# Four items in step in two unrolled rounds, with biases folded through weights, in a four-layer cross-attention kernel

### What is the reference?

```python
def _attn(x, ctx, wq, wk, wv, wo, bo, dq, dk, dv, dw):
    ...
    sim = jnp.einsum('bhid,bhjd->bhij', _fq(q, dq, 128.0, 8), _fq(k, dk, 128.0, 8)) * SCALE
    attn = jax.nn.softmax(sim, axis=-1)
    out = jnp.einsum('bhij,bhjd->bhid', _fq(attn, dw, 0.0, 8), _fq(v, dv, 128.0, 8))
    out = out.transpose(0, 2, 1, 3).reshape(b, n, D)
    return out @ wo + bo
```

### Which lines change?

`LANES` goes from 2 to 4, the loops are unrolled in Python (two rounds of four items), and each lane has one PSUM bank; where a stage needs more, it borrows a quarter of the RING (`aux`). The chains of the four lanes are issued step by step in turn (`lockstep`); keys and values of the context are made for four items at once. The betas of the norms and the value biases go through the weights once, during the recurrence, and are added as one vector (`FOLDS`, `DERIVED`); output weights are centred on the chip ahead of use, so that a norm's centred input is the sum of two matmuls. In the quantised attentions 1/sum is split into three bf16 parts on VectorE (`split`), spread by bf16 matmuls, and the division by the step is folded in the ones that make the sums. In the quantised self-attention scores and exponentials of one half of the heads (RING slot 0) are issued between the spreads, products and output matmuls of the halves before (slot 1).

```diff
-LANES = 2
-PAIRS = B // LANES
+LANES = 4
+QUADS = B // LANES
...
+def lockstep(chains):
+
+    live = list(chains)
+    while live:
+        live = [g for g in live if next(g, DONE) is not DONE]
...
+def long_levels(e, a):
+
+    e.self_keys(0)
+    for l in range(LANES):
+        e.rows(a, l, a.row_groups[:2])
+        if l:
+            e.turn(a, l - 1)
+        if l + 1 < LANES:
+            e.self_keys(l + 1)
+        e.rows(a, l, a.row_groups[2:])
+    halves = 2 * LANES
+    for k in range(halves + 2):
+        live, last, older = k < halves, 0 < k <= halves, k >= 2
+        if live:
+            e.block(a, k, 0)
+            if k == 0:
+                e.turn(a, LANES - 1)
+        if last:
+            e.half_den(a, k - 1, 1)
+            e.invert(a, k - 1)
+        if live:
+            e.block(a, k, 1)
+        if older:
+            e.convert(a, k - 2)
+        if live:
+            e.block(a, k, 2)
+        if last:
+            e.spread(a, k - 1, 0)
+        if live:
+            e.half_den(a, k, 0)
+        if older:
+            e.outs(a, k - 2)
+        if last:
+            e.spread(a, k - 1, 1)
+        if live:
+            e.block(a, k, 3)
...
+def other_layers(e, quad):
+
+    lockstep(each(e.to_l1))
+    short_attention(e, A_L1)
+    lockstep(each(e.to_a1))
+    long_levels(e, A_A1)
+    lockstep(each(e.to_a2) + [e.context(A_A2, quad)])
...
+            def centered(l, weight, *more):
+                dst = bank(l, "scaled")
+                last = mm(dst[:, 0:S], f["center"], x(l), start=True, stop=weight is None)
+                if weight is not None:
+                    last = mm(dst[:, 0:S], weight, ON[:, l, :], start=False, stop=True)
+                last.then_inc(*sig["center"].one(l))
+                return dst
...
+            def block_(a, k, g):
+                l, h = divmod(k, 2)
+                if g == 0 and h == 0:
+                    pe.wait_ge(*sig["mt"].next("pe", l))
+                r = ring("exp", l, 0)
+                scores(a, l, 4 * h + g, r).then_inc(*sig["cols"].one(l))
...
+            def spread(a, k, ch):
+                l, h = divmod(k, 2)
+                if ch == 0:
+                    pe.wait_ge(*sig["split"].next("pe", l))
+                r = ring("quantised", l, 1)
+                for i in range(4):
+                    last = mm(r[:, i * S:i * S + S], pick[:, 2 * i + ch, :], SPLIT[:, k % 4, :], start=True, stop=True)
+                last.then_inc(*sig["spread"].one(l))
...
+            def split(l, k):
+
+
+                dve.wait_ge(*sig["inverse"].next("dve", l))
+                whole = RS[:, k, :]
+                v.tensor_copy(TOP[:, :], whole).then_inc(*sig["top"].one(l))
...
+            def spread(a, k, ch):
+                l = k // 2
+                dve.wait_ge(*sig["spread"].next("dve", l))
+                to = LEVEL_BYTES[2 if ch else k % 2]
...
+                if ch:
+                    dve.wait_ge(*sig["quantised"].last())
+                    v.tensor_copy(LEVELS[1][:, :], to[:, :]).then_inc(*sig["levels1"].one(l))
...
-            with dve.Fori(0, PAIRS) as i:
-                s = sig["main"]
-                new_pair("main", i)
...
+            for q in range(QUADS):
+                quad[0] = q
+                other_layers(e, q)
```

More of the change, by code:

```diff
@@ L109 @@
 SLOT_PARTS = [(a, b) for a in range(2) for b in range(2)]
-C_LOADS = 4 + 2 * len(SLOT_PARTS)
+C_LOADS = 5 + 2 * len(SLOT_PARTS)
 W_LOADS = 2 + 2 * len(SLOT_PARTS)
[L114 to L153, removed]
@@ L156, in feed_both @@
[L156 to L197, removed]
+X_LOADS = 6
@@ new lines, with each, short_attention @@
+DONE = object()
+ALL = LANES
+def lockstep(chains):
+    live = list(chains)
+    while live:
+        live = [g for g in live if next(g, DONE) is not DONE]
+def each(to):
+    return [to(l) for l in range(LANES)]
+def short_attention(e, a):
+    for l in range(LANES):
+        e.rows(a, l, a.row_groups)
+        if l:
+            e.turn(a, l - 1)
+    for l in range(LANES):
+        for c in range(a.chunks):
+            e.cols(a, l, c)
+            if c == 0 and l == 0:
+                e.turn(a, LANES - 1)
+            if c == 0 and l:
+                e.sums(a, l - 1)
+    e.flush(a)
+    e.sums(a, LANES - 1)
@@ new lines, in long_attention @@
+def long_attention(e, a):
+    e.parts(0)
+    e.pack(0)
+    for l in range(LANES):
+        e.rows(a, l, a.row_groups[:2])
+        if l:
+            e.turn(a, l - 1)
+        if l + 1 < LANES:
+            e.parts(l + 1)
+        e.rows(a, l, a.row_groups[2:6])
+        if l + 1 < LANES:
+            e.pack(l + 1)
+        e.rows(a, l, a.row_groups[6:])
+    for l in range(LANES):
+        for c in range(a.chunks):
+            e.cols(a, l, c)
+            if c == 0 and l == 0:
+                e.turn(a, LANES - 1)
+            if c == 0 and l:
+                e.sums(a, l - 1)
+    e.flush(a)
+    e.sums(a, LANES - 1)
@@ new lines, in short_levels, with feed_forward, first_layer @@
+def short_levels(e, a):
+    for l in range(LANES):
+        e.fours(a, l)
+    e.fours_end(a)
+def feed_forward(e, name):
+    blocks = [(l, g) for l in range(LANES) for g in range(FT // 2)]
+    for i, (l, g) in enumerate(blocks):
+        e.inner(name, l, g)
+        if i >= 2:
+            e.second(name, *blocks[i - 2])
+    for l, g in blocks[-2:]:
+        e.second(name, l, g)
+    e.fed(name)
+def first_layer(e):
+    lockstep([e.base()] + each(e.to_l0))
+    short_attention(e, A_L0)
+    lockstep(each(e.to_u))
@@ L209, in __init__, with nothing, one @@
         self.to_l0, self.to_u, self.to_l1, self.to_a1, self.to_a2, self.to_f2 = to_l0, to_u, to_l1, to_a1, to_a2, to_f2
         self.to_sa, self.to_ca, self.to_f3, self.to_end = to_sa, to_ca, to_f3, to_end
+def nothing(*_):
+    pass
 class Signal:
[L217 to L221, removed]
+    def __init__(self, sem):
+        self.sem, self.made, self.awaited = sem, [], {}
+    def one(self, l):
+        self.made.append(l)
@@ L222, in one, with next, last @@
         return self.sem, 1
[L224 to L230, removed]
+    def next(self, engine, l):
+        self.awaited.setdefault(engine, []).append(l)
+        return self.sem, len(self.awaited[engine])
+    def last(self):
+        return self.sem, len(self.made)
@@ L236, with check @@
+    def check(self, name):
+        for engine, lanes in self.awaited.items():
+            assert lanes == self.made[:len(lanes)], (name, engine, lanes, self.made)
 SLOPES = [-(2.0 ** (1 - h // 2)) if h % 2 == 0 else -(2.0 ** (-(h + 1) // 2)) for h in range(16)]
@@ L312 @@
 N_COLS = 2 * NS + 2 * P
[L315 to L332, removed]
+EVENTS = """center var proj rows cols den out maxt spread weighed turned returned inner
+square square1 logvar dev rstd exp den_read den_log inverse levels levels1 gate kmb packed packed_q repacked staged high mid kq
+scaled grown carried spun gained given normed summed stream read queries kread qb kb klb km vb vread vq rowmax maxhi maxparts mt o top split
+quantised gated rest rest_k part u result derived taken""".split()
 def build(nc, xT, ctxT, probsT, mask, maskT, weights, narrow, vectors, steps, biases, cf, cb, outT):
@@ new lines, in bank, with side_bank, ring, x @@
+            def bank(l, event):
+                claim([4 + l], event, l)
+                return BANK[l]
+            def side_bank(i, event, l):
+                claim([i], event, l)
+                return aux(i)
+            def ring(event, l, slot=None):
+                if slot is None:
+                    slot = ring_at[0] % 2
+                    ring_at[0] += 1
+                claim([2 * slot, 2 * slot + 1], event, l)
+                return RING[slot]
+            def x(l):
+                return XS[:, LANES * quad[0] + l, :]
@@ new lines, in to_f2, with to_sa @@
+            def to_f2(l):
+                yield from added(l, "a2", 2)
+                pass_("summed", l)
+            def to_sa(l):
+                yield
+                pe.wait_ge(*sig["summed"].next("pe", l))
+                dst = bank(l, "rest")
+                mm(dst[:, :].rearrange("p (o t d) -> p o t d", o=2, t=QT), f["mean"],
+                   BIAS[:, :, :].rearrange("p o (t d) -> p o t d", t=1).broadcast_to([P, 2, QT, D]), start=True, stop=False)
+                for o, n in enumerate(("sa_q", "sa_k")):
+                    for t in range(QT):
+                        at = o * S + t * D
+                        last = mm(dst[:, at:at + D], x(l)[:, t * P:(t + 1) * P], w(n), start=False, stop=(o, t) == (1, QT - 1))
+                last.then_inc(*sig["kq"].one(l))
+                yield
@@ new lines, in cols, with flush, sums @@
+            def cols(a, l, ch):
+                if ch == 0:
+                    pe.wait_ge(*sig["repacked" if a.alibi else "mt"].next("pe", l))
+                for gi in range(ch * a.step, (ch + 1) * a.step):
+                    r = ring("exp", l)
+                    scores(a, l, gi, r).then_inc(*sig["cols"].one(l))
```

(173 more changed lines are left out.)

1766 lines of the change are left out of this document (873 added, 893 removed).

### What did one profiled run look like?

The page is one execution under the profiler, slowest core; times in us unless marked ns, Lnnn a source line. Parts: engine busy times, 40 slices in busy tenths (PEclk is TensorE's granted clock), DMA queues, the critical chain, the costliest instruction groups (busy, mean ns, idle before and its releaser), DMA issues.

```text
span 1426.0 us, 21100 instructions
## 1 busy us (share of the span) xinstructions
PE 1108.0 (78%) x8571; PEld 644.8 (45%) x8571; DVE 658.2 (46%) x1315; ACT 573.2 (40%) x1043; POOL 9.8 (1%) x16
## 2 busy tenths in 40 slices
PE   5777799986878688768787887587768875977687
PEld 3444355543345454324455543244555532535444
DVE  4444300045383724463747144737472447354733
ACT  2333133314554254246542642365425413744344
POOL 2000000000000000000000000000000000000000
PEclk9888899988788799868796998687979985978899
DMA  7000000000000000000000000000000000000000
GB/s 202 0 0 0 1 0 1 0 1 1 1 0 1 1 2 1 9 1 1 1 0 1 2 1 9 1 1 1 0 1 2 1 10 0 1 1 0 1 2 8
DMA packets 10864, 9.61 MB, mean 7 GB/s; under 512 B 8976, under 2 KB 9104, under 8 KB 10448
## 3 DMA queue, kind: packets, MB, share of 16 engines
q1 hardware_dynamic: 10768, 8.23, 2.0%
HBM read 7.18 MB, written 1.05 MB: 6 GB/s over the span
## 4 chain that ended last, share of the span: by engine, by line
PE 52%; DVE 29%; ACT 11%; issue 7%; DMA 1%; DVEq 0%; SPq 0%; ACTq 0%
DVE MX L1317 10%; PE BANK L676 9%; PE BANK L943 6%; PE BANK L571 5%; DVE PT L1374 4%; PE RING L941 4%; PE RING L742 4%; ACT PT L1032 3%; PE RING L806 3%; PE BANK L559 3%; PE RING L783 3%; PE RING L630 3%; PE RING L644 2%; PE BANK L563 2%; PE BANK L816 2%
## 5 line engine op out<-in xcount | busy, mean ns | idle before, releaser
L1317 DVE TENSOR_REDUCE MX<-RING 128x4 f32<-128x1024 f32 (+2 forms) x192 | 217.9, 1174 | 27.4 <-PE RING L606 12.0
L1032 ACT ACTIVATE PT<-RING 128x1024 f32<-128x1024 f32 (+1 forms) x112 | 104.4, 962 | 220.4 <-PE RING L747 193.3
L630 PE MATMUL RING<-KM,Q 64*128 64x512 f32 (+2 forms) x352 | 94.7, 599 | 46.1 <-DVE MX L1317 45.5
L1032 ACT ACTIVATE PT<-RING,QSC 128x1024 f32<-128x1024 f32 x80 | 85.1, 1113 | 112.0 <-PE RING L747 112.0
L676 PE MATMUL BANK<-PT,CF 128*32 128x256 f32 x1472 | 114.2, 403 | 5.6 <-ACT PT L1032 5.6
L742 PE MATMUL RING<-Q,KM 64*128 64x256 bf16 (+1 forms) x640 | 101.5, 366 | 10.3 <-DVE MT L1344 6.1
L1396 DVE TENSOR_TENSOR ON<-BANK,RS 128x256 f32<-128x256 f32 x32 | 13.6, 425 | 192.3 <-ACT RS L1045 192.3
L943 PE MATMUL BANK<-CB 128*128 128x512 bf16 x255 | 99.3, 389 | 0.0
L1190 ACT ACTIVATE HALVES<-RING 64x8 f32<-64x8 f32 x255 | 43.8, 172 | 106.6 <-PE RING L941 106.6
L982 ACT ACTIVATE SQLV<-BANK 128x256 f32<-128x256 f32 (+1 forms) x80 | 29.7, 372 | 133.9 <-PE BANK L559 133.6
L1374 DVE TENSOR_TENSOR SQLV<-PT,RING 128x2048 uint8<-128x2048 f32 (+1 forms) x16 | 28.1, 1753 | 117.8 <-PE RING L783 117.8
(11 more groups left out here) (155 smaller groups left out, 1814.4 us busy)
## 6 DMA issues: line engine op xcount, KB each, us to landing
W<-in_weights SPq DMA_DIRECT2D x1, 1920.0 KB, 7.8
XS<-in_xT SPq DMA_DIRECT2D x1, 1024.0 KB, 6.5
out<-XS SPq DMA_DIRECT2D x4, 256.0 KB, 2.6
W<-in_weights SPq DMA_DIRECT2D x1, 768.0 KB, 8.1
CB<-in_cb SPq DMA_DIRECT2D x1, 712.0 KB, 8.0
PT<-in_mask SPq DMA_DIRECT2D x1, 512.0 KB, 4.6
PT<-in_maskT SPq DMA_DIRECT2D x1, 512.0 KB, 6.7
CF<-in_cf SPq DMA_DIRECT2D x1, 376.0 KB, 3.2
```

The source lines that it names most:

```text
L630: last = mm(dst, q[side, t * P:(t + 1) * P], km[side, g * 512:g * 512 + n], start=True, stop=not a.mask)
L1032: fn(to, of, ACT.Exp, scale=1.0 if a.alibi and a.groups[gi][0] % 2 else scale).then_inc(*s[l]["exp"].one())
L1317: v.tensor_reduce(dst, src, AX.X, ALU.max).then_inc(*s[l]["rowmax"].one())
```

### How long did it take before?

| what | value |
|---|---|
| time, median of 3 runs | 1430.99 us (1428.83 to 1437.96) |
| the profiled execution: its time, its span | 1427.84 us, 1426.0 us |
| TensorE matmul busy | 1108.0 us (78%) |
| VectorE busy | 658.2 us (46%) |
| ScalarE busy | 573.2 us (40%) |
| granted TensorE clock, mean of the span | 0.855 |
| the chain that ended last, by engine | PE 52%, DVE 29%, ACT 11%, issue 7% |

### What did the forecast say?

No engine was taken as the limit all the way; the rest was latency of two lanes' chains. 1431 less 136 for two main rounds and 40 for the first layer gives 1255 us, range 1200 to 1325.

### What happened to the run time?

New time over old: 0.919, so faster.

The changed kernel takes 1314.66 us (median of 4; 1313.7 to 1316.93) where the kernel before takes 1429.91 us beside it, a ratio of 0.919 (95% interval 0.915 to 0.924). The profiled execution has a span of 1312.4 us against 1426.0, 113.6 us less.

What follows compares the result with a forecast made beforehand.

Steps and rivals of the forecast that it cites:

- the scan: The recurrence between first layer and main rounds: claimed to stay as it was, with no term in the sum.
- The first layer's gain: First layer: 30 us a pair before, claimed to go from 120 to about 80 us, saving 40.
- The main rounds: The two rounds of four items: each claimed to save 68 us, two together 136.
- the sum of the entries: Eight entries ahead of attentions and feed-forwards: 170 us for four items claimed to fall to about 95, saving 75 per round.
- the quantised self-attention from row maxima on: Quantised self-attention after its entry: claimed to lose, 18 us for columns and levels and 5 for wider masks on VectorE.
- the other attentions and feed-forwards: Row maxima, feed-forward and float attentions: claimed to keep their work and lose only borders, about 16 us per round.
- Levels beside exponentials: Quantised self-attention's columns and levels: 84 us for four items claimed to become eight halves of 92 plus 10 of run-out.
- the shared slot: Quantised self-attention: scores and exponentials alternate in one ring slot, 9.5 us per half, about 11.5 with the product wait.
- four items in step: Entries: four lanes in step have about 17 us of work on each engine where one pair takes 19.7.
- shorter chains: Entries: folded biases claimed to shorten the chains, part of the fall from 170 to about 95 us per round.

Runs made afterwards that it cites:

- the run with the extra burst: The changed kernel with 20 filler matmuls back to back after the recurrence's last fold (step 124): 1315.07 us (one run).

### Why the direction and the range were right and the centre was 60 us too low

**The recurrence, taken as untouched, lost 40 us.** The forecast had the scan (the recurrence) stay as it was, a term of nothing. From the first layer's end to the sum that ends the recurrence the time went from 154.1 to 194.5 us. The biases' folds and the first context matmuls had been put into 30 of the 255 steps of the recurrence in the place of the filler matmuls; with the first of them the granted clock fell from 1.00 to 0.50 and stayed there for 130 us, and a step of 0.54 us took 0.85. With these matmuls all ahead of the recurrence the kernel took 1283.65 us instead of 1314.66, at a clock of 0.98. So about 28 of the 40 us are the clock, and 12 are the folds and their waits, which that run still pays. The 40 us are two thirds of the miss: 1255 was forecast, and with the clock kept the kernel takes 1284. The trace of the kernel before held the warning: its recurrence ran at 1.00 with a filler in each step and 20 ahead of the first.

The Trainium skill, in "TensorE: Matmul & The Clock Gate" (section "What's actually happening"), says that the throttled level is the default and that activity releases it. The trace agrees as to two levels, 0.50 and 1.00, and a burst of 20 fillers did bring the clock from 0.50 to 1.00 within 6 us.

**The first layer's gain was met in size by luck.** 40 us were forecast, 37.6 measured. The forecast took 30 us for a pair; in the trace of the kernel before a pair takes 34.7 (from 43.4 to 147.5 us for three), 139 for four. The changed kernel takes 46.0 for its second four items (63.9 to 109.9 us). By these lengths the two rounds save 47 us, and 9 are lost again at the start: the layer's own first matmul begins at 14.2 us, behind the first folds, instead of 11.3, and the first four items take longer than the second.

**The main rounds gained 58 us each, not 68.** Read on one pair before, doubled, and the first round after: the sum of the entries (the projections and norms ahead of each attention and feed-forward) went from 177 to 111 us per round, 65 less where 75 was forecast; the quantised self-attention from row maxima on went from 126.5 to 137.7, 11 more where 23 was forecast; the other attentions and feed-forwards gained 9 where 16 was forecast. That makes 63; the pair that was read is 2 us longer than the mean of the four, and the round 1 us shorter than the mean of the two. The sizes were off, the signs right.

**Levels beside exponentials cost 8 us per round, and the shared slot is at most a part of it.** The forecast had the exponentials of the quantised self-attention share one slot of the score buffer and wait for a product, 11.5 us for each half of an item's heads, 102 us for four items with run-out against 84. They take 93.3: a half takes 10.2, so this term was put too high. With the second block of scores moved to the other slot the kernel took 1307.78 us, 7 us less and not the 15 that were expected of it: the chain from sums through split, spread, 2.3 us product and second spread back to the last block is 9.7 us long by itself.

**Why the entries are shorter was put too simply.** The forecast gave the saving to four items in step, with about 17 us of work on each engine in the entry of the quantised self-attention, and to shorter chains. The work was put right: TensorE, VectorE and ScalarE are busy 16.1, 18.2 and 18.6 us there. But the entry takes 26.0, as the overlap is not complete. And neither reason is most of the saving. With the chains issued two by two the kernel took 1336.56 us, 22 more; with TensorE also waiting for the first two items' end before the second two, 1359.5, 45 more in all; with the passes of the folded biases put back and the centring behind the residual again, 1324.07, 9 more. Unrolling alone took 12 us off the kernel before. Together these are 66 of the 154 us that the first layer and the rounds gained, if they add up.

The other 88 us no run has isolated. The timelines point to where they are: the end of a round with the entry of the next one's first attention went from 40.3 us for four items (two loop turns with copies of states, masks and context, and the first projections after them) to 19.0; the entry of the float self-attention from 24.2 to 14.0, as its splitting into parts moved beside the row maxima; the quantised attention over the context from 47.0 to 38.5. That is 40 us per round, which includes the unrolling; it is read from the traces and not tried.

The busy times of the entries say what kind of gain it is. For four items TensorE's idle time there fell from 54 to 28 us per round; the two-by-two order with waits gave 16.5 of these 27 back. Its busy time fell more, from 122 to 84 us: it has 398 matmul records instead of 484, and the granted clock over the entries, weighted by their lengths, is 0.89 instead of 0.74. VectorE's busy time fell from 91 to 59 us. So more than half of what the entries gained is work that was taken out of them or moved beside the row maxima, or that ran at the higher clock; how much of each, no run has tried.

So the main cause of the measured 8% is that the entries of the two rounds became shorter, by 65 us per round, so that the rounds of four need 1008 us where four pairs needed 1124, with the first layer 38 us shorter. Of these gains, 45 us are shown to be latency that four items share at an entry and two had paid twice; the larger rest, less work and a higher clock in the entries, is read from the traces. Against it stand 40 us of a recurrence at half clock with the folds in it, shown by the run that gave 31 us back. The range held by 10 us: the rounds' gain was put 20 us too high and the recurrence's loss was left out, both in the same direction.

### What carries over to other kernels?

Where a loop is kept at full clock by filler matmuls, each filler is part of the schedule: put other matmuls ahead of the loop, not in the fillers' place, and read the granted clock of the stretch, as a busy share of 100% stands beside either level. To overlap stages of a chain, first add up the longest ring of waits, the order of issue included (here 9.7 us per half); freeing a buffer gains only down to that ring. Before giving a gain to the order of issue, undo the order alone: here four in step against two by two was 22 of 154 us. Then compare busy and idle time of the stretch: idle time that went speaks for shared latency, busy time that went for less work or a higher clock.

### What was not expected of the hardware?

- One step whose filler of 512 columns was replaced by a one-column fp32 matmul was followed within about 1 us by a fall of the clock from 1.00 to 0.50 (at 214 us in the run with the extra burst), though TensorE stood idle no longer than 0.44 us there. In the changed kernel, with 24 such steps in a row, the clock fell as soon and stayed at 0.50 for 130 us.
- Fillers kept beside the folds held the clock for only about 4 us: 1.00 until 175 us, 0.50 from 176.
- At 0.50, steps that each hold a filler didn't bring the clock back (0.50 from 200 to 300 us in the changed kernel, where most steps hold one); 20 fillers back to back did.
